# Narrow-head attention on one core: sums spread over a round, a full-row mask, unread matmuls with the first scores, ones in row groups

**Profile.** One profiled execution on the slowest core, in us unless ns is written; L12 is line 12 of the kernel. 1 busy time (PEld: TensorE's weight loads), 2 busy tenths in 40 slices (PEclk: granted clock), 3 DMA queues, 4 the chain that ended last, 5 costly groups with the idle time before them and its releaser, 6 DMA issues. The chain is left out here.

```text
span 2472.4 us, 33928 instructions
## 1 busy us (share of the span) xinstructions
PE 2116.3 (86%) x11528; PEld 1074.2 (43%) x11528; DVE 1378.9 (56%) x3748; ACT 1097.1 (44%) x2500; POOL 574.1 (23%) x1029
## 2 busy tenths in 40 slices
PE   7878777899989899889968887778999898899898
PEld 2223345545544444446522233454454444444465
DVE  4344486454665765665533444954545567656654
ACT  2334443354554554552123344443545545545521
POOL 2221131132322322230022211312323223322300
PEclk7557778899999999999965589798999999999999
DMA  3000000010001000000030000000100010000000
GB/s 102 1 1 1 1 1 1 1 41 1 1 1 52 1 1 1 1 1 1 5 107 1 1 1 1 1 1 3 39 1 1 1 52 1 1 1 1 1 1 9
DMA packets 24411, 27.05 MB, mean 11 GB/s; under 512 B 2885, under 2 KB 20398, under 8 KB 23726
## 3 DMA queue, kind: packets, MB, share of 16 engines
q1 hardware_dynamic: 24238, 24.83, 3.2%
HBM read 23.77 MB, written 1.05 MB: 10 GB/s over the span
## 5 line engine op out<-in xcount | busy, mean ns | idle before, releaser
L1864 POOL TENSOR_SCALAR probs<-probs,rden 128x666 f32<-128x666 f32 (+4 forms) x672 | 431.3, 642 | 1156.1 <-DVE rden L1620 1151.7
L1356 ACT ACTIVATE probs<-psum,negmax 128x666 f32<-128x666 f32 (+4 forms) x672 | 405.2, 604 | 649.1 <-DVE negmax L1607 646.9
L1607 DVE TENSOR_REDUCE negmax<-psum 128x1 f32<-128x666 f32 (+4 forms) x672 | 391.0, 583 | 220.5 <-PE psum L1036 98.6
L1047 PE MATMUL psum<-ident,probs 128*128 128x128 f32 (+1 forms) x2368 | 355.8, 284 | 112.6 <-ACT probs_t L1365 45.4
L1072 PE MATMUL psum<-probs_t,v_arena 128*64 128x512 f32 (+4 forms) x1664 | 334.4, 504 | 45.0 <-ACT probs_t L1365 31.6
L1047 PEld LDWEIGHTS psum<-ident,probs 128*128 128x128 f32 (+1 forms) x2368 | 252.0, 138 | 253.0 <-issue 172.5
L1615 DVE COPY probs_t<-psum 128x512 f32<-128x512 f32 (+2 forms) x320 | 193.3, 604 | 172.8 <-PE psum L1047 172.8
L1034 PE MATMUL psum<-kp,qx 128*128 128x128 f32 (+3 forms) x832 | 269.5, 417 | 13.9 <-ACT probs L1356 11.9
L1547 DVE TENSOR_REDUCE peaks<-psum 128x4 f32<-128x616 f32 (+2 forms) x160 | 150.5, 946 | 210.5 <-PE psum L886 115.8
L1365 ACT ACTIVATE probs_t<-psum 128x512 f32<-128x512 f32 (+4 forms) x384 | 199.6, 520 | 81.6 <-PE psum L1047 75.9
L1031 PE MATMUL psum<-kp,qx 128*128 128x512 f16 (+1 forms) x1024 | 187.7, 306 | 2.9 <-ACT probs L1356 2.9
(11 more groups left out here) (252 smaller groups left out, 2744.5 us busy)
## 6 DMA issues: line engine op xcount, KB each, us to landing
w_b<-in_w_e SPq DMA_DIRECT2D x4, 1024.0 KB, 7.0
w_b<-in_w_qkv SPq DMA_DIRECT2D x2, 1536.0 KB, 9.6
w_a<-in_w_kv SPq DMA_DIRECT2D x2, 1024.0 KB, 6.1
x_t<-in_x_t SPq DMA_DIRECT2D x4, 256.0 KB, 2.9
x<-in_x SPq DMA_DIRECT2D x4, 256.0 KB
w_a<-in_w_kvl SPq DMA_DIRECT2D x2, 512.0 KB, 4.6
w_b<-in_w_o SPq DMA_DIRECT2D x2, 512.0 KB, 10.5
w_a<-in_w_ql SPq DMA_DIRECT2D x2, 512.0 KB, 3.6
```

Source lines behind the costliest of these rows:

```text
L1047: mm = pe.transpose(bk[0:n, c:c + P], probs_of(st, ug, t)[:, k0:k0 + n], ident[:, :])
L1356: act.activation(probs_of(st, ug, st.tile(t)), score_slot(st, n)[:, 0:w], ACT.Exp, bias=negmax[:, ug % 2, t:t + 1], accum_out=den[:, ug % ...
L1607: dve.tensor_reduce(negmax[:, ug % 2, t:t + 1], score_slot(st, n)[:, 0:st.keys[st.tile(t)]], AXX, ALU.max, negate=True).then_inc(max_ready ...
L1864: pool.tensor_scalar(pr, pr, rden[:, ug % 2, t:t + 1], 1.0, ALU.mult, ALU.mult).then_inc(probs_ready.sem, 1)
```

**Timings so far.**

| | before |
|---|---|
| median of 3 runs | 2469.66 us (2469.38 to 2489.09) |
| profiled execution, its own time | 2474.05 us |
| its span in the profile | 2472.4 us |
| mean granted TensorE clock over the span | 0.892 |
| busy: TensorE, VectorE, ScalarE, GpSimd | 2116.3, 1378.9, 1097.1, 574.1 us |
| the opening's 20 unread matmuls, 128x384, mean of one | 454 ns |
| scores of self attention, 32x384 (line 874), mean of one in 30 to 200 us | 486 ns |
| dots, 32x384 (line 912), mean of one there | 497 ns |

**Computes.**

```python
def _L0_attn_ref(x, Wq, bq, Wk, bk, Wv, bv, Wp, bp):
    q = proj(Wq, bq); k = proj(Wk, bk); v = proj(Wv, bv)          # 16 heads of 8
    energy = jnp.einsum('bhqd,bhkd->bhqk', q, k)
    out_of_window = jnp.abs(idx[:, None] - idx[None, :]) > WINDOW  # 128
    energy = jnp.where(out_of_window, fmin, energy)
    att = jax.nn.softmax(energy / scaling, axis=-1)
    out = jnp.einsum('bhqk,bhkd->bhqd', att, v)
    ...
def _L0_xattn_ref(query_vectors, key_input_flatten, value_input_flatten, attention_mask, ...):
    scores = jnp.einsum('bhqd,bhsd->bhqs', q, k)
    scores = scores + attention_mask.astype(scores.dtype)[:, None, None, :] * -100.0
    probs = jax.nn.softmax(scores, axis=-1)
    ctx = jnp.einsum('bhqs,bhsd->bhqd', probs, v)
    ...
x = _layernorm(x + _L0_attn_ref(...), axis=-1)
x = _layernorm(x + _L0_xattn_ref(x, ctx_1024, ctx_1024, mask_BxS2_ik1, ...), axis=-1)
```

**Patch.**

- Self attention's four sums, at places 5.8, 7.6 and 10.8 of the second round and 1.0 of the third, go to 8.4, 11.4, 2.4 and 5.4. What follows them (taking the sums, untangling, the end of the stage, the features of the next) moves back by 2.9 to 3.7 units.
- Cross attention's mask matmul contracts over all 128 rows, with -100 in row 0 alone, and no longer over a head's 32 rows.
- Each of the six score items of the first quad gets one matmul of 512 columns, identity by constants, whose result the scores then overwrite. The opening's unread matmuls are 16 of 512 columns and no longer 20 of 384.
- The matmul with ones comes ahead of the dots of its item. It still uses the head's 32 rows, of a larger constant that holds ones in those rows alone.

```diff
-        ones_all = sb("ones_all", [P, P], BF16)
+        ones_of = sb("ones_of", [P, 4, P], BF16)
...
-        sums_at = {"self": ((1, 5.8), (1, 7.6), (1, 10.8), (2, 1.0)), "cross": ((1, 10.5), (2, 1.2))}
+        sums_at = {"self": ((1, 8.4), (1, 11.4), (2, 2.4), (2, 5.4)), "cross": ((1, 10.5), (2, 1.2))}
...
-                beside_put(n + 2, 1.9, "take sums", st, n)
+                beside_put(n + 2, 5.5 if st is self_ else 1.9, "take sums", st, n)
                 if n < len(quads) - 1:
-                    beside_put(n + 2, 3.5, "untangle", st, n)
+                    beside_put(n + 2, 7.2 if st is self_ else 3.5, "untangle", st, n)
             if g == 3 and n < len(quads) - 1:
-                beside_put(n + 2, 6.1, "turn out", st, j)
-                beside_put(n + 2, 8.4, "end", st, j)
-                beside_put(n + 2, 11.2, "end2", st, j)
+                late = 2.9 if st is self_ else 0
+                beside_put(n + 2, late + 6.1, "turn out", st, j)
+                beside_put(n + 2, late + 8.4, "end", st, j)
+                beside_put(n + 2, late + 11.2, "end2", st, j)
                 if st is self_:
-                    beside_put(n + 3, 1.4, "features", cross, j)
-                    beside_put(n + 3, 3.4, "prep", cross, j)
+                    beside_put(n + 3, late + 1.4, "features", cross, j)
+                    beside_put(n + 3, late + 3.4, "prep", cross, j)
...
+                dve.memset(neg100[0:1, :], -100.0)
                 for r in range(4):
-                    dve.memset(neg100[32 * r:32 * r + 1, :], -100.0)
+                    dve.memset(ones_of[32 * r:32 * r + 32, r, :], 1.0)
...
-                    def warm():
-                        for n in range(20):
-                            pe.matmul(sums_bank[:, 0:3 * P], ident_bf[:, :], m_win[:, :, :].rearrange("p a c -> p (a c)"), start=True, stop=True)
+                    def unread(bk, n):
+                        for _ in range(n):
+                            pe.matmul(bk[:, :], ident_bf[:, :], ones_of[:, :, :].rearrange("p r c -> p (r c)"), start=True, stop=True, skip_group_check=True)
...
                         banks = ring_slot("quad score", n, item)
+                        if n == 0:
+                            unread(banks[0], 1)
...
-                                mm = pe.matmul(banks[h][:, 0:2 * C], neg100[own, :], mask_bf[own, j, :, :].rearrange("p a c -> p (a c)"),
+                                mm = pe.matmul(banks[h][:, 0:2 * C], neg100[:, :], mask_bf[:, j, :, :].rearrange("p a c -> p (a c)"),
...
-                        for e, (k, c0, q0, q1) in enumerate(tiles):
-                            for h in range(2):
-                                own = slice(32 * (2 * pair + h), 32 * (2 * pair + h) + 32)
-                                pe.matmul(banks[h][:, c0:c0 + q1 - q0], k_quads[own, n % 4, k * P:(k + 1) * P], q_quads[own, n % 4, q0:q1],
-                                          start=(e == 0), stop=True, skip_group_check=True)
                         q0, q1 = tiles[0][2], tiles[-1][3]
                         for h in range(2):
                             own = slice(32 * (2 * pair + h), 32 * (2 * pair + h) + 32)
-                            mm = pe.matmul(banks[h][:, 0:q1 - q0], ones_all[own, :], crests[own, n % 2, q0:q1], start=False, stop=True, skip_group_check=True)
+                            pe.matmul(banks[h][:, 0:q1 - q0], ones_of[own, 2 * pair + h, :], crests[own, n % 2, q0:q1], start=True, stop=True, skip_group_check=True)
+                        for k, c0, q0, q1 in tiles:
+                            for h in range(2):
+                                own = slice(32 * (2 * pair + h), 32 * (2 * pair + h) + 32)
+                                mm = pe.matmul(banks[h][:, c0:c0 + q1 - q0], k_quads[own, n % 4, k * P:(k + 1) * P], q_quads[own, n % 4, q0:q1],
+                                               start=False, stop=True, skip_group_check=True)
...
-                            warm()
+                            unread(sums_bank, 16)
```

More of the change, by code:

```diff
@@ L634, in _ @@
                 dve.memset(ones[:, :], 1.0)
-                dve.memset(ones_all[:, :], 1.0)
+                dve.memset(ones_of[:, :, :], 0.0)
                 dve.memset(ones_own[:, :], 0.0)
```

**Predicted.** The prediction took TensorE, mostly at its lower clock, to bound self attention's rounds. From 2469.7 us it took 21 for the wait and 25 for the clock and added 3 for unread matmuls: 2427 us, range 2385 to 2461.

**After the run.** Change in run time: -4.7%.

The changed kernel takes 2357.48 us (median of 4 runs, 2353.10 to 2365.56) against 2469.52 us before (median of 4, 2468.93 to 2489.09): ratio 0.9532, 95% interval 0.9476 to 0.9588. The profiled execution, the longest of the four, took 2365.56 us; its span is 2364.0 us, and its mean granted clock 0.937 against 0.892.

A forecast was written before the change was run, and what follows sets the result against it.

The forecast's parts named there:

- TensorE bounds these stages, at the lower clock: Self attention's rounds: TensorE is the limit, busy 82.3 of 100 us at clock 0.60; VectorE has 38.8, ScalarE 38.1.
- The wait goes, up to 21 us: Self attention: moving the first sum from 5.8 to 8.4 ends its 2.65 us average wait for GpSimd, up to 21 us.
- Even spacing holds the clock: Self attention: sums spread evenly may raise the mean clock from 0.60 to about 0.80 between 30 and 200 us.
- idle time between them gone: Self attention: named beside even spacing of the sums as a condition under which they may hold the higher clock.
- The size of the clock term, 25 us: Stretch from 30 to 200 us: matmuls shrink by 35 us at the higher clock, about 25 reaching the end.
- The full-row mask costs nothing, cross attention gains little: Cross attention: the mask over all rows costs about nothing, and the stage gains little; no size in the sum.
- Unread matmuls, 3 us; order of the ones, nothing: First quad: six unread matmuls of 512 columns add about 0.5 us each, 3 us; the ones' order costs about nothing.
- The other side, a steady 0.50 and 2480 us: Counter-case: thinly spread sums leave the clock at 0.50 throughout, later stages start lower, 2480 us; no chance of its own.

**Why the prediction was wrong.**

The change made the kernel 112 us faster (2469.5 to 2357.5 us). The main cause is one wait in self attention, paid in both passes of the program. The heads are taken in groups of four (quads), and each quad has four sums of values weighted by its exponentials. Before, the first of them stood right behind the transposed scores ("dots") whose corners GpSimd had still to cut, and TensorE stopped for 2 to 3 us once per quad. The new places put it where the cut is long done. With all of the change kept and this first sum alone put back, the kernel took 2444.4 us, 87 us more than the changed kernel: 0.990 of the kernel before on the same chip, against 0.953 with the whole change.

**The sum counted one pass of two.** This is the step that failed most. The prediction took about 43 us off (21 for the wait, 25 for the clock, less 3 for added work) and took it once, from the stretch at the start of the trace. The program loops twice over all its stages: self attention's scores begin at 20.4 us and again at 1257.2 us, and the page's line of clocks shows the second low stretch. Self attention gave 46.4 us in the first pass and 39.4 us in the second. Twice the prediction's 43 would have been about 2384 us, just under its range; the true time was 2357 us, and most of the rest is cross attention.

**TensorE bounds these stages, at the lower clock.** Right. It was busy 130 of 156 us at a clock of 0.58, VectorE 66 and ScalarE 54.

**The wait goes, up to 21 us.** Right for one pass: 18.2 us of recorded waits for GpSimd in the first self stage and 17.6 us in the second became none; TensorE's idle time over both stages fell by 32.2 us.

**Even spacing holds the clock.** Wrong as a mechanism. Six self stages with even spacing and without the wait took 109.7 to 125.5 us at a clock of 0.64 to 0.78. With the sums later but as unevenly spaced as before, and even with all four in one burst, four such stages took 109.8 to 112.8 us at 0.76 to 0.79. What these kernels share is that TensorE doesn't wait for the cut. Six self stages with the wait (before, with the first sum put back, and with added matmuls) took 141.9 to 171.5 us at 0.54 to 0.64. The wait costs more than its own length: with the first sum put back, 14.6 us of waits in the first self stage went with a stage 32.2 us longer. How much more is uncertain, because the stages without the wait differ by up to 16 us among themselves. The trace of before shows the clock at one hole: eight equal matmuls took 0.64 us right behind the wait and 1.08 us two microseconds on. That the hole brought this fall about is inferred, as no run took away the wait and left the sum in its old place. And the absence of holes is not enough to lift the clock: in the changed kernel with the mask back in row groups, TensorE was busy 49.6 of 50 us at 0.50 in the first self stage, with no wait for GpSimd. The prediction did put "idle time between them gone" beside the spacing, but gave the credit to the spacing.

The Trainium skill, page "TensorE: Matmul & The Clock Gate", section "HAM oscillation — how this bites in real kernels", describes a matmul kernel that waits for DMA between its bursts and starts each burst throttled. The traces here agree in part: the stages with a wait in every quad have the lower clock, but behind the hole at 79 us of the kernel before the first eight matmuls still ran fast, and the fall came after them.

**The size of the clock term, 25 us.** By TensorE's busy time the clock gave 30.4 us in the first self stage and 23.1 us in the second. That is near for one pass, by luck, as the reason given was another.

**The full-row mask costs nothing, cross attention gains little.** Wrong, though the size is less certain than in self attention. Cross attention gave 14.6 and 7.5 us. With the new places alone its two stages stayed at 112.3 and 110.9 us; with everything but the full-row mask they took 105.4 and 108.3 us, against 97.8 and 97.6 us, and the kernel took 2389.5 us. The mask's matmuls themselves took more time for it, not less: from 135 to 215 us they occupy TensorE for 13.5 us (60 of them) in the changed kernel and for 9.2 us (56 of them) with the new places alone, where those of two row groups run side by side. What goes with the gain is the granted clock of the stage: 0.85 to 0.97 in eight cross stages with the full-row mask, 0.76 to 0.85 in eight without. The edge of one range is that of the other, so the mask is not the only thing that sets it. That the rows a matmul uses might move the clock was not in the sum.

**Unread matmuls, 3 us; order of the ones, nothing.** Not isolated. Self attention took 110.4 and 120.1 us without them and 109.7 and 117.0 us with them, so they bring little there. Cross attention with neither them nor the full-row mask took some 5 us a pass more than without the mask alone; whether that is the order of the ones, the state of the clock on entry or chance stays open.

**The other side, a steady 0.50 and 2480 us.** Did not come: in self attention the evenly spread sums ran at 0.64 to 0.78 on average. The long stretch at 0.50 just told shows that part of this fear was sound.

Two things are left open. Evenly spaced sums gave 2357.5 us, shifted and bunched ones 2377.7 and 2375.9 us on another chip. The difference lies in cross attention (98 us a pass against 100 to 109 us), not in self attention, and the ratios to the kernel before overlap, so a small worth of even spacing is neither shown nor excluded. And what the chip counts when it grants a clock isn't known from these runs. The hole in every quad and the mask over all rows each moved the time and the mean clock of the kernel; the stages of single traces vary beyond that.

**What to carry to other kernels.**

Count the passes before pricing a stage: instruction counts and the clock line of the whole page show whether the stretch one has studied comes again. Where TensorE runs at the lower clock, look first for a short wait that comes back every round, and move its consumer one or two items later in the static order; here the self stages gained 85.8 us for 35.8 us of recorded waits. Adding 48 dense matmuls a pass while the wait stayed only cost time here (2506 us against 2482 us on that chip). And look at several traces before crediting an edit with a stage: the cross stages of kernels with the same mask differ by up to 11 us.

**What the runs showed of the hardware.**

A TensorE that is busy without a break can stay at the lower clock: 10.00 of 10 us at 0.50 in the kernel before, and 49.63 of 50 us at 0.50 in the changed kernel with the mask in row groups, in code that the changed kernel ran at 0.97. The Trainium skill, page "TensorE: Matmul & The Clock Gate", section "What's actually happening", puts the clock down to how busy the engine has been recently. The stages with holes agree, with 0.54 to 0.64 against 0.64 to 0.79 without, and these fully busy stretches do not: there busy time alone does not tell the clock.

Cross stages whose mask matmuls run over 128 rows, with zero weights in 127 of them, had a clock of 0.85 to 0.97, those with 32 rows 0.76 to 0.85. The whole kernel's mean clock was 0.937 to 0.946 in four executions of the changed kernel, and 0.913 to 0.924 in six with the mask alone back on 32 rows, on another chip. So rows that add nothing to the result seem to count; the reason is not shown.

Adding 48 matmuls of 128 rows and 384 columns to a stage with a hole of 2 to 3 us per quad lifted its clock by 0.03 only.

Two holes of over 2 us went with a fall of the clock outside self attention too: in a later stage of the changed kernel TensorE waited 2.40 and 2.28 us at 392 and 396 us, with a clock of 1.00 from 386 to 392 us and of 0.50 from 398 to 404 us. Shorter waits did not bring the clock down: from 60 to 110 us of the changed kernel TensorE waited up to 1.5 us at a time, at a granted clock of 0.97.

The changed kernel still starts each pass at the lower clock: from 30 to 50 us and from 1200 to 1250 us it was granted 0.50.
